# The last synthesis level of a wavelet tokenizer on TensorE, stacks cleared in pieces, and low parts of probabilities on GpSimd

## The edit

Four things.

1. The last synthesis level leaves VectorE. One output phase (even or odd row, even or odd column) is low part, plus or minus each gated band. TensorE adds these four terms up in PSUM: identity times low part, and for each band a diagonal matrix with plus or minus its gate (`gate_diag`, six per tile, made by ScalarE from the identity) times the band, all 128 x 128 against 128 x 512 in fp32 (`synth`). Four phases per tile alternate between the two banks of `scoresT_ps`, and ScalarE copies each to its place in a new tile `rec_tile` (`synth_left`). SP writes `rec_tile` instead of `x_tile`; the third tile is loaded once tile 0's sums are formed and the fourth once tile 1 is split; GpSimd's splits of tiles 2 and 3 wait until the phases of tiles 0 and 1 have been copied (`syn_left`), since they write the same low parts and bands.
2. TensorE's order: phases of tile 0 ahead of tile 1's sums, phases of tile 1 behind the first twelve ticks, phases of tile 2 behind the next twelve, phases of tile 3 one by one in ticks -5, -2, 1 and 4.
3. The stacks are cleared in five pieces each. Stack 0 is cleared behind the split of tile 2, stack 1 behind that of tile 3, stack 2 in ticks 0 to 4 and stack 3 in ticks 15 to 19.
4. GpSimd makes all low parts of probabilities; VectorE makes none. Also VectorE's copy of the sums is gone, and the low halves of the three projection weights, until now one behind each of tiles 0, 1 and 2, all stand in tile 0.

```diff
+    SYN3 = (-5, -2, 1, 4)
...
+            diag = tb("gate_diag", [P, 6, P])
...
-            def clear(p):
-                G.memset(QS[p][:].bitcast(F32), 0.0).then_inc(stack_filled, 1)
-                g.wait_ge(stack_filled, 2 * p + 1)
-                G.memset(KS[p][96:P].bitcast(F32), 1.0).then_inc(stack_filled, 1)
-                g.wait_ge(stack_filled, 2 * p + 2)
+            def clear(p, k):
+                if k < 4:
+                    G.memset(QS[p][:, 2 * k:2 * k + 2].bitcast(F32), 0.0).then_inc(stack_filled, 1)
+                else:
+                    G.memset(KS[p][96:P].bitcast(F32), 1.0).then_inc(stack_filled, 1)
+                g.wait_ge(stack_filled, 5 * p + k + 1)
...
-                if n % 3 == 2:
-                    return
                 g.wait_ge(pa_done, N + 1)
                 G.tensor_tensor(probs(b, 1, n), pf[N % 3][:].rearrange("p (a q) -> p a q", a=4 if n % 3 == 2 else 2),
-                                probs(b, 0, n), ALU.subtract).then_inc(pb_done, 1)
+                                probs(b, 0, n), ALU.subtract).then_inc(pc_done if n % 3 == 2 else pb_done, 1)
...
-                    g.wait_ge(rec_done, t - 1)
+                    g.wait_ge(syn_left, 4 * (t - 1))
...
+                    if t == 0:
+                        g.wait_ge(low_done, 4)
+                    if 0 <= t < 5:
+                        clear(2, t)
+                    if t == 15:
+                        g.wait_ge(syn_left, 16)
+                        for x in range(2):
+                            g.wait_ge(rec_out[x], 32)
+                    if 15 <= t < 20:
+                        clear(3, t - 15)
...
             tile(1)
             tile(2)
             g.wait_ge(wt_ps, 3)
-            clear(0)
-            clear(1)
-            g.wait_ge(filled, 4)
+            for k in range(5):
+                clear(0, k)
+            g.wait_ge(filled, 3)
             ticks(FIRST, CUT[0])
             tile(3)
-            ticks(CUT[0], CUT[1])
-            g.wait_ge(rec_done, 4)
-            for t in range(2):
-                g.wait_ge(rec_out[t], 32)
-            clear(2)
-            clear(3)
-            ticks(CUT[1], LAST + 1)
+            for k in range(5):
+                clear(1, k)
+            ticks(CUT[0], LAST + 1)
...
-                sp.wait_ge(rec_done, t + 1)
-                sp.dma_start(hv[t * P:(t + 1) * P], X[t % 2][:].rearrange("p i w -> p (i w)")).then_inc(rec_out[t % 2], 16)
+                sp.wait_ge(syn_left, 4 * (t + 1))
+                sp.dma_start(hv[t * P:(t + 1) * P], Y[t % 2][:].rearrange("p i w -> p (i w)")).then_inc(rec_out[t % 2], 16)
                 sp.wait_ge(rec_out[t % 2], 16 * (t // 2 + 1))
-                if t + 2 < NTL:
-                    sp.dma_start(X[t % 2][:].rearrange("p i w -> p (i w)"), xv[(t + 2) * P:(t + 3) * P]).then_inc(x_in[t % 2], 16)
...
+            sp.wait_ge(part_done, 1)
+            sp.dma_start(X[0][:].rearrange("p i w -> p (i w)"), xv[2 * P:3 * P]).then_inc(x_in[0], 16)
+            sp.wait_ge(tiles_split, 1)
+            sp.dma_start(X[1][:].rearrange("p i w -> p (i w)"), xv[3 * P:4 * P]).then_inc(x_in[1], 16)
             tile(0)
+            ticks(FIRST, CUT[0])
             tile(1)
-            ticks(FIRST, CUT[0])
+            ticks(CUT[0], CUT[1])
             tile(2)
-            ticks(CUT[0], CUT[1])
+            ticks(CUT[1], 8)
             tile(3)
-            ticks(CUT[1], LAST + 1)
+            ticks(8, LAST + 1)
...
+            def synth(t, k):
+                n = 4 * t + k
+                if k == 0:
+                    pe.wait_ge(low_done, t + 1)
+                    pe.wait_ge(diag_done, 6 * (t + 1))
+                if n >= 2:
+                    pe.wait_ge(syn_left, n - 1)
+                i, j = k // 2, k % 2
+                terms = ((ident[:], low[t % 2][0][:]), (diag[:, 3 * i], band[t % 2][0][:, 0]), (diag[:, 1 + 3 * j], band[t % 2][0][:, 1]),
+                         (diag[:, 2 + 3 * ((i + j) % 2)], band[t % 2][0][:, 2]))
+                for m, (lhsT, src) in enumerate(terms):
+                    ins = pe.matmul(TR[n % 2][:], lhsT, src.rearrange("p r c -> p (r c)"), start=(m == 0), stop=(m == 3))
+                ins.then_inc(syn_ps, 1)
+
             def ticks(t0, t1):
                 for t in range(t0, t1):
+                    if t in SYN3:
+                        synth(3, SYN3.index(t))
+                    if t == EX:
+                        pe.wait_ge(syn_left, 16)
+                        pe.wait_ge(filled, 6)
...
             tile(0)
+            for k in range(4):
+                synth(0, k)
             tile(1)
+            pe.wait_ge(wt_lo, 3)
             ticks(FIRST, CUT[0])
+            for k in range(4):
+                synth(1, k)
             tile(2)
             ticks(CUT[0], CUT[1])
+            for k in range(4):
+                synth(2, k)
             tile(3)
             pe.wait_ge(rw1_in, 16)
-            pe.wait_ge(filled, 6)
             ticks(CUT[1], LAST + 1)
...
+                act.wait_ge(gate_done, t + 1)
+                for k in range(6):
+                    A.activation(diag[:, k], ident[:], ACT.Copy, scale=(gate, ngate)[k // 3][:, 7 + k % 3:8 + k % 3]).then_inc(diag_done, 1)
+
+            def synth_left(t, k):
+                act.wait_ge(syn_ps, 4 * t + k + 1)
+                if t >= 2 and k == 0:
+                    act.wait_ge(rec_out[t % 2], 16)
+                i, j = k // 2, k % 2
+                A.activation(Y[t % 2][:].rearrange("p (r i) (c j) -> p i j r c", i=2, j=2)[:, i, j],
+                             TR[(4 * t + k) % 2][:].rearrange("p (r c) -> p r c", r=4), ACT.Copy).then_inc(syn_left, 1)
...
+                    if t - 1 in SYN3:
+                        synth_left(3, SYN3.index(t - 1))
...
-                V.tensor_copy(z[:], part[:]).then_inc(part_done, 1)
-                c.n += 0
+                    for i, m in enumerate("qkv"):
+                        v.wait_ge(wt_hi, i + 1)
+                        V.tensor_tensor(WT[m][1][:], wps[i], WT[m][0][:].bitcast(F32), ALU.subtract).then_inc(wt_lo, 1)
...
-                for l in (2, 1, 0):
+                v.wait_ge(gate_done, t + 1)
+                for l in (2, 1):
...
-                    dst = (low_[l - 1] if l else X[p])[:].rearrange("p r (c two) -> p r c two", two=2)
+                    dst = low_[l - 1][:].rearrange("p r (c two) -> p r c two", two=2)
                     a_, b_ = su[:, 0:2 * R, 0:C], di[:, 0:2 * R, 0:C]
                     c.step(V.tensor_tensor(dst[:, :, :, 0], a_, b_, ALU.add))
-                    if l:
+                    if l == 2:
                         c.step(V.tensor_tensor(dst[:, :, :, 1], a_, b_, ALU.subtract))
                     else:
                         c.wait()
-                        V.tensor_tensor(dst[:, :, :, 1], a_, b_, ALU.subtract).then_inc(rec_done, 1)
-                v.wait_ge(rec_done, t + 1)
-                if t < 3:
-                    m = "qkv"[t]
-                    v.wait_ge(wt_hi, t + 1)
-                    V.tensor_tensor(WT[m][1][:], wps[t], WT[m][0][:].bitcast(F32), ALU.subtract).then_inc(wt_lo, 1)
+                        V.tensor_tensor(dst[:, :, :, 1], a_, b_, ALU.subtract).then_inc(low_done, 1)
...
-                    b, r = due(t, EX + 2)
-                    if b >= 0 and r % 3 == 2:
-                        v.wait_ge(pa_done, NB * b + r + 1)
-                        V.tensor_tensor(probs(b, 1, r), pf[2][:].rearrange("p (a q) -> p a q", a=4), probs(b, 0, r),
-                                        ALU.subtract).then_inc(pc_done, 1)
```

94 lines of the change are left out of this document (53 added, 41 removed).

## The computation

```python
def _split(x, axis):                     # even and odd entries along axis
    return ((x0 + x1) * INV_SQRT2, (x0 - x1) * INV_SQRT2)
def _dwt2(x):
    lo, hi = _split(x, -1)
    a, h = _split(lo, -2)
    v, d = _split(hi, -2)
    return (a, h, v, d)
def _idwt2(a, h, v, d):
    return _merge(_merge(a, h, -2), _merge(v, d, -2), -1)

for _ in range(LEVEL):                   # LEVEL = 3
    cur, h, v, d = _dwt2(cur)
    details.append((h, v, d))
aw = sigmoid(cur.reshape(B, -1) @ Wa + ba)
rec = cur * aw[:, :, None]
for (h, v, d), (Wd, bd) in zip(reversed(details), det_params):
    flat = jnp.stack([h, v, d], axis=1).reshape(B, -1)
    w = softmax(flat @ Wd + bd, axis=-1)           # three gates of this level
    rec = _idwt2(rec, h * w[:, 0, None, None], v * w[:, 1, None, None], d * w[:, 2, None, None])
```

## The kernel as it stood

| | |
|---|---|
| time, median of three runs | 1195.5 us (1194.91 to 1197.92) |
| the profiled execution | 1199.46 us, of which the span of the trace 1197.5 us |
| TensorE busy | 939.6 us, 78% of the span |
| weight loads (beside TensorE) | 806.0 us, 67% |
| VectorE busy | 734.1 us, 61% |
| GpSimd busy | 678.9 us, 57% |
| ScalarE busy | 575.2 us, 48% |
| mean granted clock of TensorE | 0.945 |

### Its profile

The page is one execution under the profiler, slowest core; times in us unless marked ns, Lnnn a source line. Parts: engine busy times, 40 slices in busy tenths (PEclk is TensorE's granted clock), DMA queues, the critical chain, the costliest instruction groups (busy, mean ns, idle before and its releaser), DMA issues.

```text
span 1197.5 us, 18952 instructions
## 1 busy us (share of the span) xinstructions
PE 939.6 (78%) x6870; PEld 806.0 (67%) x6870; DVE 734.1 (61%) x1598; ACT 575.2 (48%) x1065; POOL 678.9 (57%) x582
## 2 busy tenths in 40 slices
PE   0002147988888888877539999999999999999996
PEld 0002136767766776755318888888888888888885
DVE  6988846788888888875555345344444434544441
ACT  0000012777777877878414445444544544454442
POOL 2486041566656665656333567656656765665654
PEclk9999568899999999998759999999999999999999
DMA  8211749788688768811313545545445454555433
GB/s 209 90 54 67 158 124 141 122 127 136 130 143 134 131 126 146 137 42 37 125 55 69 107 112 86 109 110 119 97 107 114 85 106 112 109 106 108 83 53 36
DMA packets 105949, 127.59 MB, mean 107 GB/s; under 512 B 12288, under 2 KB 92160, under 8 KB 104832
## 3 DMA queue, kind: packets, MB, share of 16 engines
q1 hardware_dynamic: 81280, 92.81, 36.1%
q0 software_dynamic: 24576, 33.57, 17.2%
HBM read 79.67 MB, written 46.14 MB: 105 GB/s over the span
## 4 chain that ended last, share of the span: by engine, by line
PE 48%; DVE 2%; POOL 1%; issue 1%; ACT 0%; DMA 0%; POOLq 0%; ACTq 0%
PE y_ps L1120 15%; PE gate_ps L1106 15%; PE value_ps L1106 15%; PE xT_ps L1087 2%; DVE top_index L1260 1%; DVE top L1254 1%; DVE work L1262 0%; PE gate_ps L1129 0%; POOL out L1062 0%; POOL x_rows L1051 0%; DMA x_rows<-normed_scratch,slot_row 0%; ACT L1188 0%; ACT router_hidden L1188 0%; ACT xg_hi L1153 0%; DVE L L1252 0%
## 5 line engine op out<-in xcount | busy, mean ns | idle before, releaser
L1062 POOL DMA_INDIRECT out<-y_rows,slot_row x128 | 203.3, 1588 | 189.3 <-ACT y_rows L1166 159.9
L1229 DVE TENSOR_TENSOR hidden<-silu_g,value_ps 128x512 f32<-128x512 f32 x128 | 88.0, 688 | 306.5 <-PE value_ps L1106 171.5
L248 POOL TENSOR_TENSOR probs_k<-probs_full,probs_k 128x512 f16<-128x512 f32 x128 | 157.4, 1231 | 133.9 <-ACT probs_k L622 130.0
L1174 ACT ACTIVATE silu_g<-gate_ps 128x512 f32<-128x512 f32 x128 | 76.6, 598 | 276.7 <-PE gate_ps L1106 276.7
L1051 POOL DMA_INDIRECT x_rows<-normed_scratch,slot_row x128 | 149.6, 1169 | 56.4 <-issue 38.7
L615 ACT ACTIVATE probs_full<-scoresT_ps,log 128x512 f32<-128x512 f32 x192 | 132.4, 690 | 89.0 <-PE scoresT_ps L465 45.9
L1120 PE MATMUL y_ps<-w_hi,hidden_lo 128*128 128x256 f32 x512 | 144.9, 283 | 0.0
L1120 PE MATMUL y_ps<-w_lo,hidden_hi 128*128 128x256 f32 x512 | 144.9, 283 | 0.0
L1120 PE MATMUL y_ps<-w_hi,hidden_hi 128*128 128x256 f32 x512 | 144.7, 283 | 0.0
L622 ACT ACTIVATE probs_k<-probs_full 128x512 f16<-128x512 f32 x192 | 120.3, 627 | 0.0
L1106 PE MATMUL gate_ps<-xg_hi,w_hi 128*128 128x512 f32 x256 | 103.5, 404 | 2.1 <-ACT xg_hi L1153 2.1
(11 more groups left out here) (201 smaller groups left out, 2329.1 us busy)
## 6 DMA issues: line engine op xcount, KB each, us to landing
w_raw<-in_L_ffn_w SPq DMA_DIRECT2D x48, 512.0 KB, 4.1
q_stack<-q_scratch SPq DMA_DIRECT2D x96, 128.0 KB, 5.0
k_stack<-k_scratch SPq DMA_DIRECT2D x96, 128.0 KB, 8.2
x_tile<-in_x SPq DMA_DIRECT2D x4, 1024.0 KB, 5.1
h_scratch<-x_tile SPq DMA_DIRECT2D x4, 1024.0 KB, 3.9
hacc<-h_scratch SPq DMA_DIRECT2D x4, 1024.0 KB, 6.8
q_scratch<-q_hi SPq DMA_DIRECT2D x16, 256.0 KB, 2.2
q_scratch<-q_lo SPq DMA_DIRECT2D x16, 256.0 KB, 2.5
```

Of the source, the lines that this page charges most:

```text
L248: G.tensor_tensor(probs(b, 1, n), pf[N % 3][:].rearrange("p (a q) -> p a q", a=4 if n % 3 == 2 else 2), probs(b, 0, n), ALU.subtract).then ...
L1062: G.indirect_dma_start(out=rows, out_offset=bass.IndirectOffsetOnAxis(ap=idx[:, col:col + 1], axis=0), in_=ys[c][:, j, :], in_offset=None, ...
L1174: A.activation(sg[ft % 2][:], GP[ft % 2][:], ACT.Silu).then_inc(silu_done, 1)
L1229: V.tensor_tensor(hf[ft % 2][:], sg[ft % 2][:], VP[ft % 2][:], ALU.mult).then_inc(hf_done, 1)
```

## Expected

No engine was full; a cycle of waits through GpSimd's root, VectorE, TensorE and ScalarE set the 24.03 us period. Profiled 1199.5 - 5 (filling) - 10 (rhythm) = 1184.5, shifted to the median: 1180 us, range 1162 to 1195.

## Timing with the edit

Run time went down by 0.83%.

The changed kernel takes **1186.38 us** (median of five, 1185.41 to 1188.01) against 1195.5 us before (five, 1190.79 to 1199.73): ratio **0.9917**, 95% interval 0.9888 to 0.9947. The forecast was 1180, range 1162 to 1195, with a chance of 0.76 that it is faster by more than the 0.3% that a measurement resolves. It came out faster by 0.8%, 6 us short of the forecast.

A forecast was written before the change was run, and what follows sets the result against it.

The forecast's parts named there:

- The price of the products: TensorE's new synthesis products in the tokenizer: 32 per tile, 15.5 us with a cold start, 27.5 if never warm.
- The chain through the tokenizer: Tokenizer and filling: products, gates, splits and roots followed tile by tile to tick 0 at 166.3; filling in all -5 us.
- from there to the first transposed scores took 17.4 us, I take 1.5 off: Filling, from tick 12 to the first transposed scores: 17.4 us before, taken as 1.5 us shorter.
- near 202: Filling: sign of a right forecast, the first transposed scores start near 202 us.
- the signs: Profile signs of a right forecast, among them VectorE waiting some 10 us for batch 0's root and a period near 23.4.
- The rhythm: Attention pipeline's steady stretch: low parts moved to GpSimd cut the period from 24.03 to 23.4 us; -10 us in all.
- What I added for contention, 0.2: Rhythm: period raised from 23.2 to 23.4 us, since GpSimd's low parts beside VectorE's normalisation can take longer.
- The sum against the median: Whole kernel: profiled 1199.5 us - 5 - 10 = 1184.5, then forecast as 1180 for the median.
- The shift of 4.0 us: Whole kernel: the profiled execution was 4.0 us above the median of 1195.5, so the forecast went from 1184.5 to 1180.
- GpSimd eats the gain: Rival, rhythm: GpSimd's low parts average 1.28 us, period 24.0, only filling and early periods gain; 1190 us, chance 0.23.
- VectorE's relief counts fully: Rival, rhythm: GpSimd's root stops binding, period 21.4 us from TensorE's work plus its wait; 1162 us, chance 0.12.
- The clock does not rise: Rival, tokenizer: TensorE's product runs stay at 1.2 GHz, 27.5 us per tile instead of 15.5; 1228 us, chance 0.10.

The follow-up runs named there:

- e4: Changed kernel with each phase's four products made twice into the same bank, same output: ratio 1.0375 to the kernel before.
- e6: Changed kernel with the last tile's read-back moved behind the transfer of the first row maxima in SyncE's queue: ratio 0.9881 to the kernel before.
- e3: Changed kernel with the third low part of probabilities back on VectorE, so only tokenizer, clears and transfers differ from before: ratio 0.9999 to the kernel before.
- e9: Second run and profile of e3's kernel (changed kernel, third low part back on VectorE): ratio 0.9993 to the kernel before.
- e2: Kernel before with all low parts of probabilities on GpSimd and nothing else changed: ratio 0.9931 to the kernel before.
- e5: Changed kernel with the sixth and ninth low part of each batch back on VectorE: ratio 0.9887 to the kernel before.
- e12: Changed kernel with two low parts back on VectorE, read-back later, clears behind the roots, and VectorE's reciprocal earlier: 1159.8 us, ratio 0.9707 to the kernel before.
- e10: Changed kernel with two low parts per batch on VectorE, ahead of the transposes' low part in the same tick: ratio 1.0020 to the kernel before.
- e7: Changed kernel with both of GpSimd's clears moved behind the roots of batches 0 and 1: ratio 0.9837 to the kernel before.
- e1: Kernel before, unchanged, run again for a second profile: ratio 1.0003 to the kernel before.

## Looking back

### Why the prediction was right, and where it was not

**The price of the products** was right. A tile's four phases ran from 43.88 to about 60 (16.1 us), from 85.70 to 101.28 (15.6) and from 128.32 to 143.08 (14.8), forecast 15.5; e4 shows that what is added to them is added to the chain in full.

**The chain through the tokenizer** was right to 1.3 us up to the first root (83.33, forecast 84.6) and then ran ahead: gate product of tile 2 at 101.28 (102.7 to 103.4), the second root at 124.64 (127.8), products of tile 2 done at 143.1 (148.1), tick 0 at 161.20 (166.3). One term was mis-sized: GpSimd splits a tile in 15.4 us (60.93 to 76.30, and the next from 102.25 to 117.63), not 17.7 as in the earlier trace rows. Two such splits are 4.6 us, of which 3.2 were left at the second root, since splits and clears began or took a little more than forecast; the rest of the 5.1 us came behind it, where the products started 3.7 us after the root (4.8 in the forecast's times) and took 14.8.

**The step that failed** in the filling is "from there to the first transposed scores took 17.4 us, I take 1.5 off". It took 202.53 - 181.54 = 21.0. I followed TensorE, VectorE and GpSimd past the moved pieces, but not SyncE: its write and read-back of the last tile now stand ahead of batch 2's loads and of the row maxima, and e6 gives back 3.3 us by moving one transfer. That the first transposed scores still came "near 202" is two errors that cancel, 5.2 us early at tick 12 and 5 us late behind it. That is luck. And I counted that start as time: e3 and e9 show that with the old rhythm none of it reached the end. How much of it reaches the end with the new rhythm was not separated; e2 without it and the whole change can't be told apart. Of the signs, VectorE waited 7.5 us for the root of batch 0, not some 10.

**The rhythm** came out as summed, -10.2 for -10, but not term by term, so that agreement too is luck. The period is 22.95, forecast 23.4; the prediction's own terms add up to 23.1, not the 23.2 that it has. Rows of the changed kernel (TensorE's transposes, GpSimd's first low part of the run and its second root, VectorE behind the root and its value sum):

```profile
326.96 0.63 PE L564 MATMUL mix_a_ps<-ident,hn 128*128 128x128 f32 x4 [0.20 <-DVE v_rest L947]
...
329.63 1.16 POOL L250 TENSOR_TENSOR probs_k<-probs_full,probs_k 128x512 f16<-128x512 f32 x1 [0.49 <-ACT probs_k L652]
...
340.46 0.69 POOL L245 TENSOR_TENSOR rstd_pow<-var_eps,minus_half 128x2 f32<-128x2 f32 x1
...
341.26 0.17 DVE L805 TENSOR_TENSOR vector_ps<-vector_ps,rstd_pow 128x2 f32<-128x2 f32 x1 [2.46 <-POOL rstd_pow L245]
...
349.12 0.64 DVE L947 TENSOR_TENSOR v_rest<-mix_a_ps,bv_bcast 128x512 f32<-128x512 f32 x1
```

GpSimd's run from 329.63 to 341.15 is 11.5, as forecast, but with 0.25 us of idle time in it; VectorE's part from 341.26 to 349.76 is 8.5 (8.85), and from there to GpSimd's next run, at 352.58, are 2.8 (2.75). With 0.1 between the root and VectorE these make up the 22.95. VectorE waits 2.46 us for the root, forecast some 3.5. What I added for contention, 0.2, did not come: GpSimd's low parts average 1170 ns over all 192,

```profile
L250 POOL TENSOR_TENSOR probs_k<-probs_full,probs_k 128x512 f16<-128x512 f32 x192 | 223.2, 1170 | 66.1 <-ACT probs_k L652 65.8
```

where the group of before (L248) had 1231 ns. So eight periods gave -8.6 instead of -4.8, while the three ahead of them gave -1.0 instead of -3.6 and those behind -0.6 instead of -1.5. Ahead of them a period took 22.2 to 23.6 us before and 22.1 to 22.9 after, so before was already near the new one. The reading of the mechanism needs one more change: I took GpSimd's run for the new bound. It does close the cycle in the rows above, but e5 takes two low parts out of it and the period only falls to 22.80. Two chains lie within 0.15 us of each other, and the one that I did not follow, through the transposes' low part and the reciprocal, is the one that e12 had to break.

**The sum against the median** is the rest of the 6 us. Profile against profile the change is 13.6 us (1199.46 to 1185.83), forecast 15. But the median moved by 9.1: the profiled execution of before lies at the slow end of its scatter, as I said, and that of after in the middle of a narrow one. The shift of 4.0 us that I carried over from before to after did not apply.

**The rivals.** *GpSimd eats the gain* would have needed low parts of 1.28; they took 1.17. The Trainium skill's rule that it rested beside (GPSIMD Engine Reference, section Engine selection: elementwise work on VectorE, GpSimd about twice as slow with two inputs) agrees with the trace in its factor (1.17 against 0.64, 1.8) and says nothing of which engine has the time to spare; e5 shows that moving only the two low parts which mattered gives the whole gain, at GpSimd's slower rate. *VectorE's relief counts fully* (period 21.4) did not come; e12 comes near it with 21.7, but by the reciprocal's place and with two low parts back on VectorE. *The clock does not rise* is refuted by the phases: from the second one on, each took 3.4 us (53.11 to 56.54 for the third of tile 0), that is 0.43 per instruction.

### What to carry to other kernels

Where two chains of waits close within a few per cent of each other, taking work off one of them shows only as much as the other allows; find the second before pricing the first, and test it by giving back the part that should not matter (e5 did so with two of four low parts). When an engine's pieces are moved, walk the transfer queue as closely as the engines: a megabyte that goes out a few ticks later can stand ahead of a 16 KB transfer that everything waits for. And a pipeline that starts earlier has gained nothing until its last batch ends earlier.

### What the runs showed of the hardware

GpSimd's split of tile 2 took 15.4 us after and 17.7 before. Of the 2.3 us, 1.7 lie in its first instruction: 3.58 us before (58.88), 1.89 after (60.93). Before, it began beside VectorE's last weighted sum; after, the sums had ended at 54.2. Of before, and below it of after:

```profile
58.50 2.20 DVE L796 CUSTOM_DVE_ANT_0 col_sum_dif<-band,wband 128x1536 f32<-128x1536 f32 x1
```

```profile
60.96 1.88 DVE L868 TENSOR_TENSOR z<-z,m 128x9 f32<-128x9 f32 x1
```

The 3.58 us are the 1.82 for which VectorE's sum still ran (58.88 to 60.70) and about the 1.89 that the same instruction took after. The other way round, VectorE's step on nine columns took 1.88 us beside GpSimd's 1.89 us from 60.93, where a like step at 60.50 took 0.17. In these rows the later one ends about its own time after the earlier one's end, as if it had waited for the whole of it.

And VectorE's low part takes 1.29 us beside GpSimd's low part, 0.64 where GpSimd waits, in one period of e5:

```profile
329.85 1.15 POOL L252 TENSOR_TENSOR probs_k<-probs_full,probs_k 128x512 f16<-128x512 f32 x1
...
330.26 1.29 DVE L941 TENSOR_TENSOR probs_k<-probs_full,probs_k 128x512 f16<-128x512 f32 x1
...
335.61 0.64 DVE L941 TENSOR_TENSOR probs_k<-probs_full,probs_k 128x512 f16<-128x512 f32 x1
```

The Trainium skill, SBUF — State Buffer, section Who interferes with whom, says that a VectorE instruction with two inputs in SBUF contends with a GpSimd instruction that reads SBUF; these rows agree with it.

The granted clock of the profile is not always the clock of the products. TensorE in a stretch of after, and products of tile 0 in it:

```profile
43.00:50.00 7.00, 6.12 (x9) 1.00 0.43 150
```

```profile
45.75 4.09 PE L527 MATMUL scoresT_ps<-band,gate_diag 128*128 128x512 f32 x6
49.67 1.02 PE L527 MATMUL scoresT_ps<-low,ident 128*128 128x512 f32 x2
```

The stretch shows 1.00, but the first phase took 5.8 us (43.88 to 49.67) and its first two instructions 2.08 (43.88 in the first rows of after), where two of the next phase took 1.02. Tile 1's first phase began alike (1.91 us for its first two instructions, from 85.70), and there the granted clock reads the lower level:

```profile
85.00:87.00 2.00, 2.00 (x6) 0.50 0.00 0
```

So by their distance the first products of tile 0 ran at the lower level too. The Trainium skill, TensorE: Matmul & The Clock Gate, Part 1: The HAM clock gate, Seeing it yourself, warns that the recorded events of the clock have been seen to be unreliable; this trace agrees, and the distance of the products decided here.

A fall of TensorE's clock cost 1.5 us per period. e10 gave TensorE a wait of 1.92 to 1.94 us in each of the eight periods, instead of 1.3 in e5; five of these waits were followed by a fall and three not. Single periods with a fall stand in other profiles too: one of the eight in e2 (24.69), e4 (24.48) and e7 (24.47), two in e6 (24.49), none in before, e1, after and e5. What decides between a fall and none, these rows don't tell.
